# The copy of two PSUM value banks moves from ScalarE to VectorE in an attention-and-routing kernel

### Which function is being tuned?

```python
xn = layernorm(x)                                   # x: 4 x 4096 x 1024
s  = attn(xn)        # 16 heads of 64, low-rank q/k/v, rope, all 4096 keys, out-projection, + residual
g  = silu(ffn(xn))   # a router picks 511 rows per sequence: masked attention and a GELU MLP on those
x  = x + s * g

# inside attn, per head:
scores = einsum('bhqd,bhkd->bhqk', q, k) * scale
attn   = softmax(scores)
out    = einsum('bhqk,bhkd->bhqd', attn, v)          # divided by the row sum of exp(scores)
```

### What was edited?

ScalarE copied both banks right behind the exponential of step 3 of the next unit. Now VectorE copies them at step 4 of the next unit, ahead of its side work of that step; the semaphore that the next product and the quotient wait for is VectorE's.

```diff
@@ tensor_av
             if kc == 0 and u > 0:
-                e.wait_ge(sem["a_fl"], u)
+                e.wait_ge(sem["v_fl"], u)
@@ vector_prog
+        def copies(u):
+            e.wait_ge(sem["p_av"], QUADS * (u + 1))
+            e.tensor_copy(osa, PA).then_inc(*c.up(sem["v_own"]))
+            e.tensor_copy(osb, PB).then_inc(sem["v_fl"], 1)
+
         def quotient(u, k):
             if k == 0:
-                e.wait_ge(sem["a_fl"], u + 1)
+                e.wait_ge(sem["v_fl"], u + 1)
...
         for i in range(NS):
             u, kc = divmod(i, NKC)
+            if u and kc == 4:
+                copies(u - 1)
             if u and kc in QUOT_AT:
                 quotient(u - 1, QUOT_AT.index(kc))
...
             side.step(i)
+        copies(NU - 1)
         for k in range(len(QUOT_AT)):
             quotient(NU - 1, k)
@@ scalar_prog
-        def copies(u):
-            e.wait_ge(sem["p_av"], QUADS * (u + 1))
-            if u >= 1:
-                e.wait_ge(sem["v_ot"], u)
-            e.activation(osa, PA, AF.Copy).then_inc(*c.up(sem["a_own"]))
-            e.activation(osb, PB, AF.Copy).then_inc(sem["a_fl"], 1)
...
             e.activation(pt[:, i % RING, :], s_bank(i), AF.Exp, scale=0.125).then_inc(sem["a_ex"], 1)
-            if u and kc == 3:
-                copies(u - 1)
...
-        copies(NU - 1)
```

More of the change, by code:

```diff
@@ L206 @@
 SEMS = (
-    "a_bh a_bt a_c a_ex a_fex a_fl a_h a_ht a_own a_r a_r1 a_rm a_sin a_th a_un a_zt dA0 dA1 dA2 dA3 dBS dBX "
+    "a_bh a_bt a_c a_ex a_fex a_h a_ht a_own a_r a_r1 a_rm a_sin a_th a_un a_zt dA0 dA1 dA2 dA3 dBS dBX "
     "dC dL1 dL2 dMA0 dMA1 dMK dMT0 dMT1 dMT2 dO0 dO1 dOT0 dOT1 dPB dPC dPS dPW dRB dRW dSG0 dSG1 dST dSTW dTB dUA "
@@ L210 @@
     "dX5 dXB dXS0 dXS1 dY0 dY1 dY2 dY3 dZS dZX0 dZX1 dZX2 dZX3 g_nb g_own g_vt p_al p_av p_c p_oh p_sc p_tp p_turn "
-    "p_vb v_b v_b2 v_bs v_dig v_fo v_fr v_g v_gw v_hn v_idx v_mt v_mv v_nh v_oh v_ot v_own v_pr "
+    "p_vb v_b v_b2 v_bs v_dig v_fl v_fo v_fr v_g v_gw v_hn v_idx v_mt v_mv v_nh v_oh v_ot v_own v_pr "
     "v_rm v_rope v_sc v_st v_tab v_tk v_turn v_u v_vb v_w v_wa v_y v_z ").split()
```

### What does the profiler show before the change?

One profiled execution on the slowest core, in us unless ns is written; L12 is line 12 of the kernel. 1 busy time (PEld: TensorE's weight loads), 2 busy tenths in 40 slices (PEclk: granted clock), 3 DMA queues, 4 the chain that ended last, 5 costly groups with the idle time before them and its releaser, 6 DMA issues.

```text
span 1633.7 us, 30839 instructions; the slowest of 8 cores (1605.7 to 1633.7 us)
## 1 busy us (share of the span) xinstructions
PE 1327.3 (81%) x9600; PEld 556.3 (34%) x9719; DVE 979.8 (60%) x1930; ACT 1260.7 (77%) x1414; POOL 136.3 (8%) x167
## 2 busy tenths in 40 slices
PE   2898877976658777887479889899999899978996
PEld 1454323322223322432124334433343334323332
DVE  5688677657543577576475565565744666373434
ACT  4788777876547977987389888888888788899781
POOL 1111000022112000000000010010101000021000
PEclk9899988998978999998799999999999999999998
DMA  8643611174777222121621261352526333036566
GB/s 248 172 127 85 91 40 40 48 110 122 169 189 162 56 49 53 43 53 39 98 53 43 70 106 27 56 56 30 72 24 81 31 53 33 4 107 186 174 187 216
DMA packets 145563, 147.09 MB, mean 90 GB/s; under 512 B 74449, under 2 KB 114385, under 8 KB 144992
## 3 DMA queue, kind: packets, MB, share of 16 engines
q0 software_dynamic: 75584, 49.11, 21.7%
q1 hardware_dynamic: 55136, 87.31, 17.4%
q10 hardware_dynamic: 14688, 8.70, 1.9%
HBM read 136.77 MB, written 46.79 MB: 112 GB/s over the span
## 4 chain that ended last, share of the span: by engine, by line
PE 45%; ACT 17%; DVE 12%; issue 12%; DMA 9%; SPq 2%; ACTq 1%; DVEq 1%; another core or an unknown queue 0%; POOL 0%; POOLq 0%
ACT pt L1603 14%; PE PS L793 10%; PE PB L815 7%; PE PA L815 6%; DMA bx<-x 3%; PE PG L683 3%; DMA a_scr<-bx 3%; PE PG L449 3%; PE PG L668 3%; PE PG L477 2%; PE PG L428 2%; PE PS L732 2%; SPq L1666 2%; PE PG L586 1%; DVE r_q L842 1%
## 5 line engine op out<-in xcount | busy, mean ns | idle before, releaser
L1603 ACT ACTIVATE pt<-PS 128x1024 bf16<-128x1024 f32 x1024 | 1016.1, 1028 | 188.1 <-PE PS L793 160.7
L815 PE MATMUL PA<-pt,vt 64*128 64x512 bf16 x2048 | 547.1, 389 | 13.1 <-ACT osb L1436 5.9
L815 PE MATMUL PB<-pt,vt 64*128 64x512 bf16 x2048 | 548.0, 389 | 0.2 <-PE PB L815 0.2
L793 PE MATMUL PS<-qt,kt 64*128 64x512 bf16 x2048 | 411.6, 393 | 166.1 <-ACT pt L1603 160.7
L793 PEld LDWEIGHTS PS<-qt,kt 64*128 64x128 bf16 x2048 | 110.1, 95 | 432.0 <-issue 380.0
L815 PEld LDWEIGHTS PA<-pt,vt 64*128 64x128 bf16 x2048 | 192.2, 96 | 113.0 <-issue 34.1
L815 PEld LDWEIGHTS PB<-pt,vt 64*128 64x128 bf16 x2048 | 191.0, 97 | 87.6 <-issue 10.5
L842 DVE CAST r_q<-PG 128x512 bf16<-128x512 f32 x96 | 65.8, 685 | 91.2 <-PE PG L428 79.8
L1615 ACT ACTIVATE den<-bx,nmh,r1h 128x512 f32<-128x512 f32 x32 | 26.1, 815 | 86.3 <-DMA bx<-x 77.1
L886 DVE CAST vt<-PG 128x512 bf16<-128x512 f32 x64 | 44.0, 688 | 55.1 <-PE PG L449 52.5
L449 PE MATMUL PG<-wv,ckv 128*128 128x128 bf16 x1024 | 74.7, 226 | 0.0
(11 more groups left out here) (248 smaller groups left out, 1634.0 us busy)
## 6 DMA issues: line engine op xcount, KB each, us to landing
FA<-x SPq DMA_DIRECT2D x32, 512.0 KB, 3.9
bx<-x SPq DMA_DIRECT2D x32, 256.0 KB, 2.8
sg_scr<-bs SPq DMA_DIRECT2D x32, 256.0 KB
a_scr<-bx SPq DMA_DIRECT2D x32, 256.0 KB
mt_scr<-FA SPq DMA_DIRECT2D x32, 256.0 KB
FA<-fw POOLq DMA_DIRECT2D x32, 256.0 KB, 5.4
FA<-fw POOLq DMA_DIRECT2D x8, 1024.0 KB, 11.4
FA<-sg_scr SPq DMA_DIRECT2D x16, 512.0 KB, 6.4
```

What stands on the lines that cost most here:

```text
L793: m = e.matmul(sb_[:, h * 512:(h + 1) * 512], kt[64 * h:64 * h + 64, p % 2, kc * 128:(kc + 1) * 128], qt[64 * h:64 * h + 64, p % 2, qb * 5 ...
L815: m = e.matmul(PB if h else PA, vt[r, p % 2, k, 64 * h:64 * h + 128], pt[r, k % RING, h * 512:(h + 1) * 512], start=(k + cross == 0), stop ...
L1603: e.activation(pt[:, i % RING, :], s_bank(i), AF.Exp, scale=0.125).then_inc(sem["a_ex"], 1)
```

### How long did it take before?

| what | value |
|---|---|
| time, median of 3 runs | 1637.75 us (1630.62 to 1640.93) |
| profiled execution, its own time | 1635.28 us |
| its span on the slowest core | 1633.7 us |
| spans of the eight cores | 1605.7 to 1633.7 us |
| busy: PE, ACT, DVE | 81%, 77%, 60% |
| exponential, 128x1024 (L1603) | 1024 times, mean 1028 ns |
| ACT idle before L1603, ended by the scores (L793) | 160.7 us |
| PE idle before L793, ended by the exponential | 160.7 us, 132 times, the longest 23.0 us |
| PE idle before the product (L815), ended by the copy to `osb` (L1436) | 5.9 us, 10 times |
| DVE idle before the first transpose of the quotient (L907), ended by L1436 | 25.4 us, 10 times of 32 |
| ACT idle before L1615, ended by the load of `bx` | 77.1 us |

### Faster or slower?

New time over old: 1.018, so slower.

| | before | after |
|---|---|---|
| time, median | 1635.06 us | 1663.72 us |
| ratio | | 1.018, 95% interval 1.0124 to 1.0236 |
| mean of the eight cores' spans | 1622.7 us | 1650.9 us |
| PE idle before a unit's first product, ended by the copy to `osb`, mean of the cores | 5.8 us | 44.7 us |
| PE idle before the scores, ended by the exponential, mean of the cores | 159.9 us | 139.6 us |

The kernel became slower by 1.8%, some 29 us.

A forecast was written before the change was run, and what follows sets the result against it. No single engine bounds the attention: ScalarE and TensorE wait for each other from 640 to 1000 us, TensorE limits from 1120 to 1430. 10 us less, 11 more: about no change, 1639 us, 8 times in 10 between 1619 and 1661.

The forecast's parts named there:

- The gain of the freed ScalarE: Outside the stretch TensorE bounds, about 21 units: ScalarE without its two copies saves some 0.5 us each, so 10 us.
- The delay of the product: A unit's first product stands behind VectorE's copies: 0.7 us each at about 10 units where TensorE is the limit, 7 us.
- late chains: Units in which a rope or another chain stands just ahead of the copies on VectorE: 4 us more.
- the strongest way to a slower kernel: VectorE lags by a whole rope or GELU chain, about 2.7 us, at half the units; each product waits: about 1665 us.

### Why was the prediction wrong?

The prediction was no change (1639 us, up to 1661): 10 us gained from the freed ScalarE, 11 us lost where products wait for VectorE. The kernel took 1663.72 us against 1635.06, 1.8% slower (interval 1.2 to 2.4%).

**The main cause.** A unit's first product restarts the two banks, so it may not begin before they are copied. With the copies at step 4 of VectorE's in-order program they begin when VectorE has finished its side work of step 3 and the banks are complete, and only 1.28 us later can the product start. TensorE's wait there rose from 5.8 to 44.7 us in the mean of the cores, at about 21 of the 31 units. That the product standing behind late work is the larger part, and not the load or the wait for VectorE's turn, is shown by order alone: with ScalarE still copying, two VectorE operations of the copies' size at step 4 and a mark that the product waits for, the kernel was 2.6% above the kernel before (two runs, no interval) with the mark raised behind the operations, and 1.1% (0.2 to 1.9%) with it raised ahead of them.

**A part of it is paid through the clock.** Behind such waits TensorE's granted clock often falls from 1.00 to 0.50 (2.4 to 1.2 GHz): on one core such a stretch begins at 11 of the 31 unit starts, in the kernel before at 1. The cores' time at the lower level is 174.4 us in the kernel before and 190.8 us in the kernel after; it is 205.5 us with the mark raised behind the two operations and 179.4 us with it raised ahead. At half the clock 16 us more hold at most 8 us of lost matmul time, of the 29 us, and the 26 us between the two orders at most 13 us, of about 25 (2.6% less 1.1%). These are upper bounds worked out from the clocks; no run holds the clock and changes the wait.

**Step by step.**

1. *The gain of the freed ScalarE, put at 10 us.* With the copies left out for 30 units, so that neither ScalarE nor the product paid for them, the kernel gained 0.3% (0.04 to 0.6%), about 5 us. The sign was right, the size about twice too large. ScalarE's busy time fell by 25 us on one core, and it sat 15 us longer for scores (162.6 to 177.9 us, mean of the cores).

2. *The delay of the product, put at 7 us plus 4 us for late chains.* This is the term that failed. It took 0.7 us at some ten units of the stretch that TensorE bounds and hardly anything elsewhere, from two units' starts. Those two were read nearly right: their first products start 0.96 and 1.25 us later behind the last product of the unit before, where 0.8 and 1.4 us were worked out. They did not stand for the rest. Measured are 39 us more waiting over about 21 units (1.9 us each), in all stretches: of 46.5 us on one core 9.4 lie between 1120 and 1430 us, where TensorE is the limit, 9.8 between 640 and 1000 us and 27.3 outside both, and four units alone hold 22.4 (8.8, 5.1, 4.9 and 3.6 us). In one of these, VectorE's GELU chain runs from 1381.42 us, the copies end after 1384.83 + 0.68 us, and the product waits 3.63 us; the same unit before started its product while the chain ran. The prediction also named the strongest way to a slower kernel, a whole chain of about 2.7 us ahead of the copies at half of the units, with 1665 us. The mechanism is that one, but not its shape: few units wait for a whole chain or more and most for a part of one, and the load and the clock were not in that sum. That its time came so near is partly luck.

3. *What of that wait is paid for.* The first 18 us hardly are. With ScalarE copying as before and the product made to wait also for an empty mark at VectorE's step 4, the first products waited 24 us in the mean of the cores (20.4 of them for the mark) where they had waited 5.8, and the time rose by 0.2% (0 to 0.4%): the wait of the scores for the exponential fell at the same time from 159.9 to 142.2 us. That a later product gives ScalarE time to catch up fits this, but was not tested apart. In the changed kernel that wait fell about as far, to 139.6 us, so of 39 us some 19 remain (38.9 less 20.3).

4. *The load on VectorE, not in the sum at all.* Two operations of this size at step 4, with nothing but VectorE's own next work behind them, cost 0.8% (0.5 to 1.1%), 13 us, though VectorE is busy for 60% of the time. TensorE's side products, which wait for VectorE to empty their two banks, waited 8 us longer (56.3 to 64.2, mean of the cores); where the rest of the 13 us went was not found.

Together: 19 us that remain of the product's wait and 13 of load, less 5 for ScalarE's relief, are 27 us, beside 29 us measured. The parts were measured in different kernels and overlap, so this is a check of size and not a balance: in the changed kernel TensorE's side products waited for VectorE only 58.1 us, and what the lower clock took is no term of it. Moving the copies one step earlier on VectorE (step 3) left 26.3 us of waits at 15 products on one core and 0.5% (0.1 to 0.8%) of cost, with the time at the lower clock down at 171.5 us, so most of the loss hangs on the place of the copies and not on the engine that makes them.

A copy is also slower on VectorE: 680 ns against 607 on ScalarE (medians of the copy to `osb`, one core), and the second started 0.60 us behind the first against 0.48. No run here separates this from the rest; at 31 units, 0.2 us each for the pair (1.28 against 1.08 us), it is an estimate of 6 us at most. The Trainium skill (Perfetto Trace Analysis, "Optimizing Scalar/DVE Operations") gives a fixed access cost on PSUM of about 125 ns for VectorE and about 51 ns for ScalarE. The trace agrees in direction, with VectorE slower by 73 ns in the duration and 0.12 us from start to start; how much of either is the fixed cost is not shown.

### What carries over to other kernels?

Put a copy that releases an accumulator on an engine whose program reaches it in time, and not on the one with the lowest busy share: an in-order engine at 60% can still stand behind a chain of several operations at just that step. Before moving such an operation, read for many repeats when the new engine comes free, add the operation's own duration, and compare with the moment at which the waiting product could start. If it must move, place it ahead of the side work of the step in which its input gets ready; here that cut the loss from 1.8% to 0.5% and did not end it, and VectorE then stood 23.5 us waiting for the input.

### What did the runs show that was not expected?

- A wait of the busiest engine can be nearly free: 18 us more at the units' first products cost about 3 us, while the next wait on the same chain shrank by 17.7 us (159.9 to 142.2).
- Longer waits of TensorE came with more time at its lower clock behind them: 190.8 us where it had been 174.4, with a stretch of 0.50 beginning at 11 unit starts on one core where there had been 1.
- Two small costs did not add up when they stood in one chain: 0.2% and 0.8% alone, 1.1% together with the mark ahead of the work, 2.6% with it behind.
- Work on an engine that is busy for 60% and that no other engine waits for directly was not free: 0.8% for 62 operations of 0.69 us, with no more time at the lower clock (172.9 us beside 174.4).
